# Projections of a routed attention block moved from a stage of their own into the attention's loop

## What was changed

The projections become 24 units of one bank each: q, k and v, by pair of heads (hp) and quarter of the sequence (v units now hold four tiles of one pair of heads). Six units come before the first scores, two before the next, and the other 16 follow two by two, later one by one, in the loop of the attention; they share its three wide buffers, two units to a buffer. The attention's work goes by units of one tile and one pair of heads: the first four tiles for hp 0, then for hp 1, then tile by tile. VectorE evicts q, k and v (ScalarE did v). The bias row is computed ahead of the projections and added to the residual by GpSimd (VectorE did that). The value weights are centred in call 0 alone, at the first eight steps of the loop, stored to DRAM, and loaded from there in calls 0 and 2. The statistics and norms of the next layer keep a schedule of their own by unit.

```diff
+FFN_UNITS = [(qt, hp) for hp in range(2) for qt in range(4)] + [(qt, hp) for qt in range(4, NT) for hp in range(2)]
+PROJ = [("k", 0, j) for j in range(4)] + [("q", 0, 0)] + [("v", 0, j) for j in range(4)] + [
+    ("k", 1, j) for j in range(4)] + [("q", 1, 0)] + [("v", 1, j) for j in range(4)] + [
+    ("q", hp, j) for j in range(1, 4) for hp in range(2)]
+PROJ_LATER = {0: (8, 9), 2: (10, 11), 4: (12, 13), 6: (14, 15), 8: (16, 17), 10: (18,), 12: (19,), 14: (20,), 16: (21,),
+              18: (22, 23)}
-FFN_RING = [("scores", 0), ("scores", 1), ("scores", 2)]
+FFN_RING = [("bias", 0), ("proj", (0, 1)), ("proj", (2, 3)), ("proj", (4, 5)), ("scores", 0), ("proj", (6, 7)),
+            ("scores", 1), ("scores", 2)]
+OUT_AT = {4 * u + 14: i for i, u in enumerate(TILE_UNIT) if 4 * u + 14 < FFN_GROUPS}
 for _n in range(0, FFN_GROUPS, 2):
     FFN_RING += [("scores", _m) for _m in (_n + 3, _n + 4) if _m < FFN_GROUPS]
-    if _n % 8 == 2 and _n > 16:
-        FFN_RING.append(("out", _n // 8 - 2))
+    if _n in PROJ_LATER:
+        FFN_RING.append(("proj", PROJ_LATER[_n]))
+    if _n in OUT_AT:
+        FFN_RING.append(("out", OUT_AT[_n]))
+NEXT_STATS = list(range(11, 22)) + [23, 25, 27, 29, 31]

 # TensorE
-    pe_ffn_qkv(t, k, f, 3 * b + 2 * ci)
-    pe_ffn_attn(t, k, f)
+def pe_ffn_project(t, k, f, L, units):
+    ffn_released(t, k, f, FFN_AT["proj", units])
+    for n, u in enumerate(units):
+        kind, hp, j = PROJ[u]
+        bank = ffn_buffer(k, "proj", units)[:, n * 512:(n + 1) * 512]
+        if kind == "v":
+            pe_ffn_values(t, k, f, hp, j, bank).then_inc(k.fq, 1)
+        else:
+            pe_ffn_heads(t, k, f, L, "qk".index(kind), hp, j, bank).then_inc(k.fq, 1)
...
+    pe_ffn_bias_row(t, k, f)          # waits for the output weights (d_wo)
+    pe_ffn_project(t, k, f, L, (0, 1))
+    pe_ffn_bias_wide(t, k, f)
+    pe_ffn_project(t, k, f, L, (2, 3))
+    pe_ffn_project(t, k, f, L, (4, 5))
+    scores(0)
+    pe_ffn_project(t, k, f, L, (6, 7))
+    scores(1)
+    scores(2)
     for n in range(0, FFN_GROUPS, 2):
         for m in (n + 3, n + 4):
             if m < FFN_GROUPS:
                 scores(m)
         for m in (n - 1, n):
             if m >= 0:
                 attend(m)
+        if n in PROJ_LATER:
+            pe_ffn_project(t, k, f, L, PROJ_LATER[n])
+        if n in OUT_AT:
+            pe_ffn_out(t, k, f, OUT_AT[n])

 # VectorE, in the attention
+    centring = f == 0
     def centre_values(ch):
         strip = k.wv_strip.rearrange("p (h d) -> p h d", h=NH)
-        v.reduce_sum(k.wv_mean, strip, axis=AX.X)._wait_ge(k.d_wv, 16 * (8 * b + ch + 1)).then_inc(*c.on(k.dve))
+        v.reduce_sum(k.wv_mean, strip, axis=AX.X)._wait_ge(k.d_wv, 16 * (ch + 1)).then_inc(*c.on(k.dve))
         v.tensor_scalar(k.wv_mean, k.wv_mean, -1.0 / 128, None, ALU.mult)._wait_ge(*c.at).then_inc(*c.on(k.dve))
-        v.tensor_tensor(k.wselg[:, ch * D:(ch + 1) * D].rearrange("p (h d) -> p h d", h=NH), strip,
+        if ch >= 2:
+            v.wait_ge(k.d_wc[ch % 2], 16 * (ch // 2))
+        v.tensor_tensor(k.v_rows[ch % 2][:, 0:D].rearrange("p (h d) -> p h d", h=NH), strip,
                         k.wv_mean[:, :, None].broadcast_to([128, NH, 128]), ALU.add)._wait_ge(*c.at).then_inc(*c.on(k.wv))
...
+    evict((0, 1))
+    spread_bias()
+    evict((2, 3))
+    evict((4, 5))
+    if f == 0:
+        dve_lambda(v, k, c)
+    evict((6, 7))
+    for n in range(0, FFN_GROUPS, 2):
+        if n % 4 == 0 and n:
+            slot(n // 4 - 1)          # normalise a unit; outputs, statistics and norms that fall due
+        if n in PROJ_LATER:
+            evict(PROJ_LATER[n])
+        if centring and n < 2 * NC:
+            centre_values(n // 2)
+    for u in range(UNITS - 1, OUT_SLOT[-1] + 1):
+        slot(u)

 # GpSimd: gathers by pair of heads (k, q, v), in call 2 the output weights ahead of the first v, then
+    for tt in range(NT):
+        if f == 0 and tt % 2 == 0:
+            ch = tt // 2
+            if ch:
+                g.wait_ge(k.wv, ch)
+            g.dma_start(out=k.wv_strip, in_=w["attn_wvT"][ch * 128:(ch + 1) * 128, :]).then_inc(k.d_wv, 16)
+        if ci == 0:
+            g.wait_ge(k.d_x[tt], 16 * (b + 1))
+        g.tensor_tensor(k.x_tile(tt), k.x_tile(tt), k.bias_wide, ALU.add)._wait_ge(k.xb, f + 1).then_inc(k.xa, 1)
```

More of the change, by code:

```diff
@@ L165, in __init__ @@
         self.wsel = self.wselg[:, 0:6144]
-        self.z_ring = [self.zstrip[:, i * 256:(i + 1) * 256] for i in range(3)]
-        self.zt_ring = [self.zstrip[:, 768 + i * 256:1024 + i * 256] for i in range(3)]
+        self.z_ring = [self.zstrip[:, i * 256:(i + 1) * 256] for i in range(4)]
+        self.zt_ring = [self.zstrip[:, 1024 + i * 256:1280 + i * 256] for i in range(3)]
+        self.bias_wide = self.wselg.bitcast(F32)[:, 3072:4096]
         self.qsel = self.qk_strm[:, 0:4096]
@@ L175, in __init__ @@
         self.p_ffn = ([scr12[:, i * 1024:(i + 1) * 1024] for i in range(4)] + [self.pt[:, 0:1024], self.pt[:, 1024:2048]],
-                      [self.reg_a[:, i * 1024:(i + 1) * 1024] for i in range(6)])
+                      [self.reg_a[:, c0 * S:c0 * S + 1024] for c0 in (0, 1, 2, 4)] + [
+                          self.zstrip[:, i * 1024:(i + 1) * 1024] for i in (2, 3)])
         self.q_turned = [self.qk_strm[:, i * 1024:(i + 1) * 1024] for i in range(4)] + [
@@ L205, in __init__ @@
         self.d_wo = a("d_wo")
-        self.d_aw = [a(f"d_aw{i}") for i in range(2)]
+        self.d_aw = [a(f"d_aw{i}") for i in range(3)]
         self.d_wv = a("d_wv")
+        self.d_wc = [a(f"d_wc{i}") for i in range(2)]
         self.d_qk = [a(f"d_qk{i}") for i in range(4)]
@@ L349, with norm_slots @@
 LN_GROUPS = [g for b in range(NB) for g in (TWOS[:7] + ONES[14:] if b else ONES, TWOS, TWOS[:7] + ONES[14:])]
+NEXT_STATS = list(range(11, 22)) + [23, 25, 27, 29, 31]
+def norm_slots(groups, stats_slot):
+    at = {}
+    for lo, hi in groups:
+        for j in range(lo, hi):
+            at.setdefault(stats_slot[hi - 1] + 2 + j - lo, []).append(j)
+    return at
+FIRST_NORMS = norm_slots(TWOS[:7], OUT_SLOT)
+NEXT_NORMS = norm_slots(TWOS[:7] + ONES[14:], NEXT_STATS)
 def rstd_count(L, tt):
@@ L358, in ffn_buffer, with z_landed @@
     return k.psc[FFN_AT[kind, n] % 3]
-def z_uses(f, i):
-    return (6, 5, 5)[i % 3] * f + i // 3 + 1
+def z_landed(k, f, i):
+    return k.d_zf[i % 3], 16 * ((6, 5, 5)[i % 3] * f + i // 3 + 1)
 def core_buffer(k, kind, n):
@@ L412, in pe_router @@
         t.wait_ge(k.s_acc, 16 * R)
+        if R % 2 == 0:
+            t.wait_ge(k.fr, 16 * R)
         for half in range(2):
@@ L442, in ln2_run @@
     return k.big_b.rearrange("p (t c) -> p t c", t=NT)[:, NT - hi:NT - lo, ch * 128:(ch + 1) * 128][:, ::-1, :]
[L445 to L472, removed]
-        for ch in range(NC):
[L474 to L497, removed]
@@ L500, in ffn_released, with pe_ffn_bias_row @@
-def ffn_released(t, k, f, at):
[L502 to L508, removed]
+def pe_ffn_bias_row(t, k, f):
+    t.wait_ge(k.d_wo, 16 * (f + 1))
+    t.wait_ge(k.route["gbv"], f + 1)
+    for half in range(2):
+        for h in range(2):
+            i = t.matmul(ffn_buffer(k, "bias", 0)[0:1, half * 512:(half + 1) * 512], k.gbv[:, h:h + 1],
+                         k.wo[:, h * 1024 + half * 512:h * 1024 + (half + 1) * 512],
+                         start=(h == 0), stop=(h == 1))
+    i.then_inc(k.route["crow"], 1)
@@ new lines, in pe_ffn_bias_wide @@
+def pe_ffn_bias_wide(t, k, f):
+    t.wait_ge(k.route["crow_ev"], f + 1)
+    for half in range(2):
+        i = t.matmul(ffn_buffer(k, "bias", 0)[:, half * 512:(half + 1) * 512], k.ones_row_f32,
+                     k.bo_row[f % 2][:, half * 512:(half + 1) * 512], start=True, stop=True)
+    i.then_inc(k.route["bias"], 1)
+def pe_ffn_project(t, k, f, L, units):
[7 more added lines that the diff above has]
+            pe_ffn_heads(t, k, f, L, "qk".index(kind), hp, j, bank).then_inc(k.fq, 1)
@@ new lines, in pe_ffn_heads @@
+def pe_ffn_heads(t, k, f, L, w, hp, qb, bank):
+    if qb == 0:
+        t.wait_ge(k.wpair, 4 * f + 2 * hp + (1 if w else 2))
+    if w == 1 and hp == 0 and qb == 0:
+        for i in (14, 15) if L else range(8, 16):
+            t.wait_ge(*ln_landed(k, L, i))
+    for ch in range(NC):
+        wp = k.pair_weights(f, w, hp)[:, ch * 128:(ch + 1) * 128]
+        if f % 2:
+            for lo, hi in LN2_RUNS[qb]:
+                i = t.matmul(bank[:, (lo - 4 * qb) * 128:(hi - 4 * qb) * 128], wp, ln2_run(k, ch, lo, hi),
+                             start=(ch == 0 and lo == 4 * qb), stop=(ch == NC - 1 and hi == 4 * qb + 4))
+        else:
+            i = t.matmul(bank, wp, k.big_b[:, ch * S + qb * 512:ch * S + (qb + 1) * 512],
+                         start=(ch == 0), stop=(ch == NC - 1))
+    return i
@@ new lines, in pe_ffn_values @@
+def pe_ffn_values(t, k, f, hp, j, bank):
+    t.wait_ge(k.d_sel[4 + hp], 32 * (f + 1))
+    wv = k.wsel[:, 4096:6144].rearrange("p (s x) -> p s x", s=4)[:, 2 * hp:2 * hp + 2, :]
```

(209 more changed lines are left out.)

95 lines of the change are left out of this document (22 added, 73 removed).

## What the kernel has to compute

```python
def ffn(x):                      # called with layernorm(x)
    dist = softmax(mean(x @ Wr + br, axis=1))
    top_vals, top_idx = top_k(dist, 4)             # 4 of 16 heads, for the whole sequence
    g = softmax(sparse(top_vals))[top_idx]
    Q, K, V = x @ Wq + bq, x @ Wk + bk, x @ Wv + bv        # of the 4 heads, 64 wide, each times g
    attn = softmax(Q @ K.T / 8)                    # no mask
    return (attn @ V) @ Wo + bo

x = x + 0.5 * ffn(layernorm(x))
x = x + diff_attention(layernorm(x))
x = x + 0.5 * ffn(layernorm(x))
```

## The kernel as it stood

| | |
|---|---|
| time, median of 3 runs | 1839.06 us (1818.61 to 1996.53) |
| span of the profiled execution, slowest core | 1839.1 us |
| medians of the two dies in it | 1827.1 and 1807.7 us |
| PE busy | 1573.7 us, 86% |
| ACT busy | 1227.6 us, 67% |
| DVE busy | 1207.5 us, 66% |
| POOL busy | 296.1 us, 16% |
| chain that ended last | PE 56%, ACT 24%, DVE 8%, DMA 6%, issue 4% |

### Profiler output for the unedited kernel

One profiled execution on the slowest core, in us unless ns is written; L12 is line 12 of the kernel. 1 busy time (PEld: TensorE's weight loads), 2 busy tenths in 40 slices (PEclk: granted clock), 3 DMA queues, 4 the chain that ended last, 5 costly groups with the idle time before them and its releaser, 6 DMA issues.

```text
span 1839.1 us, 51654 instructions; the slowest of 8 cores (1802.2 to 1839.1 us)
## 1 busy us (share of the span) xinstructions
PE 1573.7 (86%) x21076; PEld 1057.5 (58%) x21076; DVE 1207.5 (66%) x2633; ACT 1227.6 (67%) x1528; POOL 296.1 (16%) x440
## 2 busy tenths in 40 slices
PE   6788799997899997698859778999889999958886
PEld 1365544446777886365534555444567888835654
DVE  6456678885578878366656377888757778856122
ACT  1159855458889994149931998555688899811996
POOL 2201100003322321201121010000222332310000
PEclk9799999998999998799979999999999999979998
DMA  9615733338122224315753265333642222240122
GB/s 231 100 31 89 126 67 88 77 86 182 37 42 46 46 36 59 48 48 151 172 130 78 58 120 102 75 87 81 156 88 37 49 42 43 38 67 14 42 81 89
DMA packets 264873, 148.91 MB, mean 81 GB/s; under 512 B 230260, under 2 KB 236420, under 8 KB 264648
## 3 DMA queue, kind: packets, MB, share of 16 engines
q1 hardware_dynamic: 230502, 71.61, 20.4%
q0 software_dynamic: 33088, 73.74, 17.4%
q10 hardware_dynamic: 1058, 0.27, 0.1%
HBM read 78.66 MB, written 33.62 MB: 61 GB/s over the span
## 4 chain that ended last, share of the span: by engine, by line
PE 56%; ACT 24%; DVE 8%; DMA 6%; issue 4%; another core or an unknown queue 1%; POOL 0%; DVEq 0%; POOLq 0%
PE ps L586 18%; PE ps L678 12%; ACT reg_a L791 12%; PE ps L655 7%; PE ps L634 5%; ACT scr L791 5%; PE ps L477 4%; PE ps L493 3%; ACT scr L863 3%; PE ps L480 2%; ACT pt L791 2%; DMA big_b<-qk_strm 2%; DMA zstrip<-zstrip 2%; ACT qk_strm L863 1%
## 5 line engine op out<-in xcount | busy, mean ns | idle before, releaser
L863 ACT ACTIVATE scr<-ps 128x1024 bf16<-128x1024 f32 x364 | 353.6, 1031 | 43.8 <-PE ps L655 43.2
L532 PE MATMUL ps<-qk_strm 64*128 64x128 bf16 x4096 | 197.2, 221 | 84.9 <-ACT reg_a L791 36.4
L791 ACT ACTIVATE reg_a<-ps 128x1024 bf16<-128x1024 f32 x256 | 237.0, 1119 | 3.1 <-PE ps L532 2.9
L678 PE MATMUL ps<-big_b,scr 128*128 128x129 bf16 x2912 | 226.4, 223 | 12.3 <-DVE zstrip L1174 5.2
L586 PE MATMUL ps<-big_b,reg_a 128*128 128x512 bf16 x1024 | 226.6, 379 | 3.3 <-DVE zstrip L1033 3.3
L532 PEld LDWEIGHTS ps<-qk_strm 64*128 64x128 bf16 x4096 | 124.9, 95 | 150.6 <-issue 139.7
L678 PEld LDWEIGHTS ps<-big_b,scr 128*128 128x128 bf16 x2912 | 176.6, 99 | 40.3 <-issue 21.5
L863 ACT ACTIVATE qk_strm<-ps 128x1024 bf16<-128x1024 f32 x180 | 179.7, 1032 | 19.0 <-PE ps L655 18.6
L791 ACT ACTIVATE scr<-ps 128x1024 bf16<-128x1024 f32 x172 | 168.3, 1097 | 8.4 <-PE ps L532 8.3
L586 PEld LDWEIGHTS ps<-big_b,reg_a 128*128 128x128 bf16 x1024 | 100.1, 98 | 124.5 <-issue 4.2
L1373 POOL TENSOR_TENSOR scr<-scr,tri_bf 128x256 bf16<-128x256 bf16 x174 | 117.5, 679 | 282.7 <-ACT scr L863 282.7
(11 more groups left out here) (166 smaller groups left out, 2649.2 us busy)
## 6 DMA issues: line engine op xcount, KB each, us to landing
x_res<-x POOLq DMA_DIRECT2D x32, 512.0 KB, 7.8
y<-x_res POOLq DMA_DIRECT2D x32, 512.0 KB, 3.5
vhat_d<-vprod SPq DMA_DIRECT2D x32, 258.0 KB, 2.8
zstrip<-attn_wvT POOLq DMA_DIRECT2D x16, 512.0 KB, 4.8
qhat_d<-zstrip SPq DMA_DIRECT2D x32, 256.0 KB, 2.7
big_b<-vhat_d POOLq DMA_DIRECT2D x4, 1032.0 KB, 9.0
big_b<-attn_wqT POOLq DMA_DIRECT2D x16, 256.0 KB, 6.1
big_b<-attn_wkT POOLq DMA_DIRECT2D x16, 256.0 KB, 4.8
```

The source lines that it names most:

```text
L532: i = t.matmul(pw[:, hi * 512 + j * 128:hi * 512 + (j + 1) * 128], k.ksel[hi * 64:(hi + 1) * 64, hp * S + kt * 128:hp * S + (kt + 1) * 128 ...
L678: i = t.matmul(k.pb[m % 2][:, hi * 129:(hi + 1) * 129], k.p_core[n % 6][:, c0:c0 + 128], k.values(kt)[:, p * 129:(p + 1) * 129], start=(kt ...
L791: s.activation(out=k.p_ffn[ci][n % 6], in_=ffn_buffer(k, "scores", n), func=AF.Exp, scale=0.125)._wait_ge(k.fs, FFN_GROUPS * f + n + 1).th ...
L863: s.activation(out=k.p_core[n % 6], in_=core_buffer(k, "scores", n), func=AF.Exp, scale=0.125)._wait_ge(k.cs, CORE_GROUPS * b + n + 1).the ...
```

## Forecast, written ahead of the run

It took ScalarE's exponentials to pace each call's attention and TensorE to bind the stretch with projections; call terms of +18, 0, -5 and -3 us summed to +10, giving 1849 us, 8 times in 10 between 1815 and 1878.

## Timing with the edit

Run time went up by 4.1%.

The changed kernel took 1908.31 us (median of 5 runs, 1895.66 to 1999.68) against 1831.61 us for the kernel before (median of 5, 1818.61 to 1996.53). The ratio is 1.0413, 95% interval 1.0331 to 1.0496: slower by 4%, some 75 us.

The account below looks back on a forecast made before the run.

Parts of the forecast that it names:

- only the exponentials of about 20 groups are hidden: Attention stretch with the projections, each call: bound by TensorE, so overlap hides only 20 groups' exponentials, worth 4 us a call.
- the ways to the other side: Ways the forecast could miss towards a faster kernel; the strongest named has early strips and a time of 1820 us.
- a cheaper centring: First call: strips land early enough that centring costs only about 10 us; the four calls together gain, time 1820 us.
- the other terms: Net changes forecast for the four feed-forward calls: +18, 0, -5 and -3 us, summing to +10 us.
- The overlap: Projections inside the attention's first 20 or so groups: exponentials hidden at 0.92 - 0.70 us each, 4 us a call.
- The centring in the first call: First call: eight centrings in the first eight steps, 9.7 us apart, stall TensorE about 35 us; net about +18 us.
- the 17 us of gains set against it: First call: the old stall of 13 us and the 4 us of overlap, both to be won back.
- The bias row in the third call: Third call: bias row ahead of all projections waits for output weights, giving back some 5 of about 10 us gained.
- The second call's crowded statistics: Second call: the next batch's statistics squeezed into fewer slots lose about as much as the 4 us gained; net 0.

## Looking back

### Why the prediction was wrong

**The main cause of the slowdown is the place of one instruction in VectorE's program.** The change moved the add of a finished output behind the normalisation of a unit whose values TensorE computes only after that output. The output sits in one of the three wide buffers that scores need too, so scores and exponentials stopped at 52 of the 64 outputs, and TensorE's waits for the add went from 3.0 us before to 80.9 us after. With the add put one normalisation earlier and nothing else touched, those waits fell to 1.5 us and the kernel took 1856.9 us instead of about 1904 (the median of the changed kernel's runs that enter the ratio); the ratio to the kernel before fell from 1.041 to 1.021. Two further kernels had the next sequence's layer-norm statistics spread evenly over the second call. With that spread alone the kernel took 1906.9 us; with the add also moved ahead, but behind the statistics of its place, it took 1835.1 us, ratio 1.003 (0.998 to 1.008). So the add's place is worth 47 us by itself and about 70 once nothing waits behind the moved add, which is nearly the whole measured loss of 75.

**The step that failed is an omission.** The prediction said that "only the exponentials of about 20 groups are hidden", worth 4 us a call, and set nothing against it behind those groups. It took the rest of the attention to stay paced by ScalarE, as it had been in the last call before. The last call's 107 or so remaining exponentials took 96.2 us before and about 122.5 us after; with the add moved ahead and the statistics spread, 100.7. The program showed it: outputs leave TensorE behind group 4u+14, and VectorE adds them after the normalisation of unit u+3, which is complete only with group 4u+15. The order of the two on each engine was not laid side by side. Nor was it among the ways to the other side: the one named there was a cheaper centring.

**The sum of the other terms was nearly right, in part by luck.** With the add out of the way (1835.1 us), the four calls differ from the kernel before by 213.6 - 196.6 = +17, 205.6 - 208.2 = -3, 187.8 - 194.6 = -7 and 192.6 - 200.9 = -8 us on the slowest core of each; by the median of the eight cores by +19.2, -0.5, -3.5 and -6.9, +8 in all. Forecast were +18, 0, -5 and -3, +10 in all. The forecast also started from 1839 us, the median of three runs of the kernel before; of five it is 1831.6.

- *The overlap* was put at 4 us a call from the difference between an exponential (0.92 us) and a group's matmuls (0.70). In a pair of kernels that load one strip for all centrings and have the add moved, taking the projections out of the loop and putting them in front made the calls 3.7 to 9.0 us longer, 6 on average. The overlap gains as forecast, and the term was a little small.
- *The centring in the first call* was sized for a wrong reason. It was to stall TensorE for 35 us, by 9.7 us from one centring to the next; the strips came about every 7.2 us, and the first 20 groups took 56.0 us, 17 more than in the third call, which centres nothing. In the 9.7 us the strip's load took 6.16 us, with two other weight loads issued right behind it on GpSimd's queue; in the changed kernel, where none are issued there, the loads took 3.84 to 5.33 us. That the other loads slowed it was not tested. The net +18 came out by luck: the stall was about 18 us too large, and the 17 us of gains set against it did not come.
- *The bias row in the third call* was to give back some 5 us by its wait for the output weights. There TensorE waited 7.57 us for them; what that cost the call was not isolated.
- *The second call's crowded statistics* were forecast to eat the gain. Spreading them alone changed nothing (220.4 us against 217.4). With the add moved they mattered: crowded, and behind the add, the call took 225.2 us, and ScalarE's logarithm waited 32.8 us for them; spread, and ahead of the add, 205.6 us and 13.1. Which of the two edits did that was not separated.
- *The lower clock* of the rest of the attention after the change, on average 0.90 to 0.92 of full against 1.00 in the last call before, is a consequence: with the add moved ahead and the statistics spread it was 1.00 again in the last call (0.94 in the third). The trace shows two levels, 1.00 and 0.50 (2.4 and 1.2 GHz). Behind one pause 16 score matmuls took 0.88 us, 0.62 at the higher level, so part of the 70 us was paid in slower matmuls rather than in the pauses; how much was not measured.

What stays open is the split of the first call's loss. With the add moved ahead and the statistics spread, its first 20 groups still took 54.0 us, against 36.9 in the third call, and that cancels what the other calls gain. A strip's load, VectorE's own 2.6 us for a centring, and the bias additions on GpSimd overlap there, and no run took all three apart.

### What to carry to other kernels

When a buffer ring is shared by two kinds of work, write down for each entry which instruction releases it, what stands in front of that instruction on its engine, and whether any of that waits for work that the engine filling the ring does only later. The engine that releases late may look idle, as VectorE did for 3.98 us before it normalised: a free engine is no proof that a release is prompt. And moving a release ahead makes what stands behind it wait for the output too: with the add moved ahead of the second call's statistics, ScalarE's logarithm waited 32.8 us for them in place of 9.9, and the exponentials behind it waited as well.

### What the runs showed of the hardware

GpSimd slowed VectorE where it was not expected. In a kernel that loads one strip for all centrings, so that GpSimd added 128x1024 float32 tiles in SBUF without a pause (16 in 38.93 us), a VectorE tensor_tensor with both inputs in SBUF took 3.33 us instead of 1.23, and a tensor_scalar of 128x8 float32 took 1.78 instead of 0.17; evictions from PSUM (0.81 us) and the tensor_reduce (1.21 us) kept their times. The Trainium skill, "SBUF — State Buffer", section "Who interferes with whom", says that a VectorE instruction with two SBUF inputs contends with a GpSimd instruction that reads SBUF, that a tensor_scalar can when it enters a two-port mode, and that a tensor_reduce never does on trn2. The trace agrees on the first and the third; the tensor_scalar was slowed, but no run shows in which mode it ran. In the changed kernel the same tensor_tensor took 1.23 us each time: GpSimd waited for a centring to end before it issued the next strip, and its next two additions (98.19 to 102.86 us) fell into VectorE's wait for that strip and its tensor_reduce, so the wait for the strips hid the conflict.
